# Inverse spreads by exp(-log/2) on ScalarE, row scaling on GpSimd, and another order inside the attention steps

## The edit

The inverse spread is no longer a power on GpSimd. ScalarE takes the logarithm of variance plus epsilon and then the exponential of minus half of it, for A and C apart, and the C result goes straight into the staged rows. The entering rows are scaled by GpSimd, with one product of 128x512 in place of four activations of ScalarE, put between the two halves of a group's scatter. The gate of the two experts was a hyperbolic tangent on ScalarE; it is now an exponential on ScalarE, with the quotient (e-1)/(e+1) formed on VectorE. The table of ScalarE that holds logarithm and exponential is loaded by hand ahead of each graph layer. In a step VectorE does the softmax weights before places, logits, routing and scores, and TensorE transposes weights and entering rows before logits and ranks.

```diff
-            def spreads(l, i):
...
-                pool.tensor_tensor(ve[:, c], mv[:, :, :, :].rearrange("p k g v -> p (k g) v")[:, c, 1],
-                                   eps[:, l, c], ALU.add).then_inc(sem("var_eps"), 1)
-                after(pool, "var_eps", e)
-                pool.tensor_tensor(rstd[e % 2][:, c], ve[:, c], neghalf[:, c], ALU.pow).then_inc(sem("rstd"), 1)
...
-                    pool.tensor_copy(stag[s][:, :, RS], rstd[e % 2][:, G:]).then_inc(sem("rstdC"), 1)
-                    pool.iota(stag[s][:, :, ID].bitcast(I32), pattern=[[P, G]], base=T * (i - 5),
-                              channel_multiplier=1).then_inc(sem("ids"), 1)
+            def scaled(n):
+                pool.wait_ge(sem(f"x_in{n % NX}"), 16 * (n // NX + 1))
+                after(pool, "rstdA", n)
+                after(pool, "tx_ps", n - 1)
+                pool.tensor_tensor(xs_[:, :, :], xb[n % NX][:, :, :], rstd[n % 2][:, :].unsqueeze(2).broadcast_to([P, G, P]),
+                                   ALU.mult).then_inc(sem("xn_g"), 1)
+
+            def identities(n):
+
+                if n >= NS:
+                    pool.wait_ge(sem(f"scattered{n % NS}"), 16 * G * (n // NS))
+                pool.iota(stag[n % NS][:, :, ID].bitcast(I32), pattern=[[P, G]], base=T * (n % NG),
+                          channel_multiplier=1).then_inc(sem("ids"), 1)
...
@@ GpSimd, a scatter
                 after(pool, "ids", n)
+                after(pool, "rstdC", n)
@@ GpSimd, the loop of a layer
-                    if i < NG + 5:
-                        spreads(l, i)
+                    if 5 <= i < NG + 5:
+                        identities(l * NG + i - 5)
                     if i in leave:
                         scatter(l * NG + leave[i], 0)
+                    if i < NG:
+                        scaled(l * NG + i)
+                    if i in leave:
                         scatter(l * NG + leave[i], 1)
@@ VectorE, moments
-                if k == "A":
-                    after(dve, "var_eps", l * (NG + 5) + g - 1)
-                elif n:
-                    after(dve, "var_eps", l * (NG + 5) + g + 4 if g else NG + 4)
+                after(dve, f"log{k}", n - 1)
@@ VectorE, gates of the first layer
-                dve.tensor_tensor(ka[:, 0:w], k1[:, 0:w], k2[:, 0:w], ALU.max)
+                after(dve, "eg", b - 1)
+                dve.tensor_tensor(hd[:, 0:w], mb[:, 0:w], ma[:, 0:w], ALU.subtract).then_inc(sem("hd"), 1)
...
-                after(dve, "th", b - 1)
-                link(dve.tensor_tensor(hd[:, 0:w], ma[:, 0:w], mb[:, 0:w], ALU.subtract))
-                dve.scalar_tensor_tensor(hd[:, 0:w], sd[:, 0:w], 0.5, hd[:, 0:w], ALU.subtract, ALU.mult).then_inc(sem("hd"), 1)
+                link(dve.tensor_tensor(ka[:, 0:w], k1[:, 0:w], k2[:, 0:w], ALU.max))
...
-                    after(dve, "th", b)
+                    after(dve, "eg", b)
+                    link(dve.tensor_scalar(ga[:, 0:w], eg[:, 0:w], 1.0, None, ALU.add))
+                    link(dve.reciprocal(gb[:, 0:w], ga[:, 0:w]))
+                    link(dve.scalar_tensor_tensor(ga[:, 0:w], eg[:, 0:w], 1.0, gb[:, 0:w], ALU.subtract, ALU.mult))
+                    link(dve.scalar_tensor_tensor(gb[:, 0:w], sd[:, 0:w], 0.5, ga[:, 0:w], ALU.subtract, ALU.mult))
...
@@ VectorE, the loop of a layer
+                    if 0 <= i - 2 < NG:
+                        weights(n - 2)
                     if i in PART[l][3]:
                         places(PART[l][3][i])
...
                     if 0 <= i - 1 < NG:
                         scores(n - 1)
-                    if 0 <= i - 2 < NG:
-                        weights(n - 2)
@@ ScalarE
+            act.preload_act_table_set("natural_log_exp_and_others")
...
-                        act.activation(th[:, 0:ORDER[b][1] * G], hd[:, 0:ORDER[b][1] * G], ACT.Tanh).then_inc(sem("th"), 1)
+                        act.activation(eg[:, 0:ORDER[b][1] * G], hd[:, 0:ORDER[b][1] * G], ACT.Exp).then_inc(sem("eg"), 1)
...
+                    if i < NG:
+                        after(act, "momentsA", n)
+                        if n == 0:
+                            act.wait_ge(sem("iotas"), 1)
+                        after(act, "rstdA", n - 1)
+                        act.activation(lv[:, 0, :], mv[:, 0, :, 1], ACT.Ln, bias=eps[:, 0:1]).then_inc(sem("logA"), 1)
+                    if 0 <= i - 5 < NG:
+                        after(act, "momentsC", n - 5)
+                        after(act, "rstdC", n - 6)
+                        act.activation(lv[:, 1, :], mv[:, 1, :, 1], ACT.Ln, bias=eps[:, 1 - l:2 - l]).then_inc(sem("logC"), 1)
+                    if i < NG:
+                        after(act, "logA", n)
+                        after(act, "xn_g", n - 2)
+                        act.activation(rstd[n % 2][:, :], lv[:, 0, :], ACT.Exp, scale=-0.5).then_inc(sem("rstdA"), 1)
                     if 0 <= i - 5 < NG:
                         after(act, "x1_ps", n - 5)
                         after(act, "lg_ps", n - 6)
                         act.activation(x1T[:, :], XP[:, :], ACT.Copy).then_inc(sem("x1T"), 1)
-                    if i < NG:
-                        act.wait_ge(sem(f"x_in{n % NX}"), 16 * (n // NX + 1))
-                        after(act, "rstd", l * (NG + 5) + i)
-                        after(act, "tx_ps", n - 1)
-                        for q in range(G):
-                            last = act.activation(xs_[:, q, :], xb[n % NX][:, q, :], ACT.Copy, scale=rstd[(l * (NG + 5) + i) % 2][:, q:q + 1])
-                        last.then_inc(sem("xn_g"), 1)
+                    if 0 <= i - 5 < NG:
+                        after(act, "logC", n - 5)
+                        act.activation(stag[(n - 5) % NS][:, :, RS], lv[:, 1, :], ACT.Exp, scale=-0.5).then_inc(sem("rstdC"), 1)
...
+            act.preload_act_table_set("natural_log_exp_and_others")
             graph_layer(1)
@@ TensorE, the loop of a layer, moved from behind logits and ranks to ahead of them
+                    if 0 <= i - 2 < NG:
+                        after(pe, "pm", n - 2)
+                        after(pe, "x1T", min(n - 5, l * NG + NG - 1) if i >= 5 else l * NG - 1)
+                        turn(XP, pm, "pt_ps")
+                    if i < NG:
+                        after(pe, "xn_g", n)
+                        after(pe, "xT", n - 1)
+                        turn(TP, xs_, "tx_ps")
                     if l == 0 and i in (1, 2):
                         routing_weights(i - 1)
                         first_bias(i - 1)
```

More of the change, by code:

```diff
@@ L106, in program @@
         cmat = sb("cmat", [P, P])
-        eps = sb("eps", [P, 2, 2 * G])
-        neghalf = sb("neghalf", [P, 2 * G])
+        eps = sb("eps", [P, 2])
         mask = [sb(f"mask{l}", [P, P], BF16) for l in range(2)]
@@ L150, in program @@
         mv = sb("mv", [P, 2, G, 2])
-        ve = sb("ve", [P, 2 * G])
-        rstd = [sb(f"rstd{s}", [P, 2 * G]) for s in range(2)]
+        lv = sb("lv", [P, 2, G])
+        rstd = [sb(f"rstd{s}", [P, G]) for s in range(2)]
         hg = [sb(f"hg{s}", [P, T]) for s in range(3)]
@@ L175, in program @@
         hd = sb("hd", [P, RB])
-        th = sb("th", [P, RB])
+        eg = sb("eg", [P, RB])
+        ga = sb("ga", [P, RB])
+        gb = sb("gb", [P, RB])
         ka = sb("ka", [P, RB])
@@ L382, in _ @@
                                pattern=[[-1, P]], channel_multiplier=1).then_inc(sem("ident"), 1)
[L383 to L386, removed]
+            pool.memset(eps[:, 0:1], EPS)
+            pool.memset(eps[:, 1:2], EPS * EPS / (1.0 + EPS))
             pool.iota(revi[:, :], pattern=[[-1, E1]], base=E1, channel_multiplier=0)
@@ L398, in _ @@
             pool.memset(pad[:, ID:ID + 1].bitcast(I32), NOWHERE).then_inc(sem("pad"), 1)
-            def spreads(l, i):
-                n = l * NG + i
-                e = l * (NG + 5) + i
-                c = slice(0 if i < NG else G, 2 * G if i >= 5 else G)
-                if i < NG:
[L406 to L411, removed]
-                pool.tensor_tensor(ve[:, c], mv[:, :, :, :].rearrange("p k g v -> p (k g) v")[:, c, 1],
-                                   eps[:, l, c], ALU.add).then_inc(sem("var_eps"), 1)
-                after(pool, "var_eps", e)
-                pool.tensor_tensor(rstd[e % 2][:, c], ve[:, c], neghalf[:, c], ALU.pow).then_inc(sem("rstd"), 1)
[L416 to L421, removed]
-                    pool.tensor_copy(stag[s][:, :, RS], rstd[e % 2][:, G:]).then_inc(sem("rstdC"), 1)
-                    pool.iota(stag[s][:, :, ID].bitcast(I32), pattern=[[P, G]], base=T * (i - 5),
-                              channel_multiplier=1).then_inc(sem("ids"), 1)
+            def scaled(n):
[9 more added lines that the diff above has]
+                          channel_multiplier=1).then_inc(sem("ids"), 1)
             def scatter(n, half):
@@ L684, in places @@
                 if l == 0:
-                    after(dve, "th", b)
+                    after(dve, "eg", b)
```

(7 more changed lines are left out.)

## What the kernel has to compute

```python
def _layernorm(x, axis=-1, eps=1e-05):
    m = jnp.mean(x, axis=axis, keepdims=True)
    v = jnp.var(x, axis=axis, keepdims=True)
    return (x - m) / jnp.sqrt(v + eps)
...
    # graph block (first layer: slope 0.2, elu at the end; second: slope 0.01, relu at the end)
    h = jnp.matmul(x, W)
    s1 = jnp.einsum('bnf,f->bn', h, a1)
    s2 = jnp.einsum('bnf,f->bn', h, a2)
    e = jax.nn.leaky_relu(s1[:, :, None] + s2[:, None, :], negative_slope=alpha)
    attention = jnp.where(adj[None, :, :] > 0, e, NEG_BIG)
    attention = jax.nn.softmax(attention, axis=-1)
    h_prime = jnp.matmul(attention, h)
    return jax.nn.elu(h_prime)
...
    # experts of the first layer: 8 experts, the best two weighted by a softmax of their two logits
    logits = jnp.einsum('bsd,de->bse', xn, Wr) + br
    top_vals, top_idx = jax.lax.top_k(logits, K)
    w = jax.nn.softmax(top_vals, axis=-1)
...
    # experts of the second layer: 32 experts, the best one alone
    idx = jnp.argmax(logits, axis=-1)
...
    x = x + _L0_gnn_ref(_layernorm(x, axis=-1), adj, L0_gnn_W, L0_gnn_a)
    x = x + _L0_ffn_ref(_layernorm(x, axis=-1), ...)
    x = x + _L1_gnn_ref(_layernorm(x, axis=-1), adj, L1_gnn_W, L1_gnn_a)
    x = x + _L1_ffn_ref(_layernorm(x, axis=-1), ...)
```

## The kernel as it stood

| | |
|---|---|
| time, median of 3 runs | 1305.08 us (1302.74 to 1306.39) |
| profiled execution, its own time | 1300.48 us |
| span of its trace | 1298.6 us |
| TensorE (PE) busy | 1013.0 us, 78% |
| VectorE (DVE) busy | 721.6 us, 56% |
| ScalarE (ACT) busy | 690.9 us, 53% |
| GpSimd (POOL) busy | 736.9 us, 57% |

### One profiled run, no edit

One profiled execution on the slowest core, in us unless ns is written; L12 is line 12 of the kernel. 1 busy time (PEld: TensorE's weight loads), 2 busy tenths in 40 slices (PEclk: granted clock), 3 DMA queues, 4 the chain that ended last, 5 costly groups with the idle time before them and its releaser, 6 DMA issues.

```text
span 1298.6 us, 27039 instructions
## 1 busy us (share of the span) xinstructions
PE 1013.0 (78%) x7093; PEld 878.8 (68%) x7093; DVE 721.6 (56%) x3197; ACT 690.9 (53%) x2248; POOL 736.9 (57%) x866
## 2 busy tenths in 40 slices
PE   4788888874079999999996798898883187788874
PEld 3566777763069999999995677776772165565653
DVE  5578999988135555555553498888885022222211
ACT  2789989882035555555553787777770022222221
POOL 3146478877624444444444147777877256666666
PEclk9899999996579999999998999989985555555555
DMA  9033332341366666666663012212212445454550
GB/s 186 14 103 123 108 100 67 89 94 47 93 170 186 188 184 182 187 186 186 178 185 98 9 46 73 67 62 63 66 37 65 115 130 133 130 132 132 141 133 19
DMA packets 173476, 146.43 MB, mean 113 GB/s; under 512 B 29010, under 2 KB 144572, under 8 KB 173328
## 3 DMA queue, kind: packets, MB, share of 16 engines
q1 hardware_dynamic: 151024, 108.66, 32.4%
q0 software_dynamic: 18272, 34.15, 7.7%
q10 hardware_dynamic: 4032, 1.89, 0.5%
HBM read 96.27 MB, written 52.17 MB: 114 GB/s over the span
## 4 chain that ended last, share of the span: by engine, by line
PE 40%; issue 20%; DVE 14%; SPq 12%; ACT 5%; POOL 4%; another core or an unknown queue 3%; DMA 2%; POOLq 0%; ACTq 0%; DVEq 0%
PE bank L1114 12%; PE bank L1099 11%; PE bank L990 4%; SPq L368 3%; SPq L371 3%; DVE pm L587 3%; PE bank L1020 2%; PE bank L1010 2%; SPq L285 2%; DVE nmax L611 2%; PE bank L1019 2%; POOL xs L433 2%; DVE stC L484 2%; PE bank L1111 1%
## 5 line engine op out<-in xcount | busy, mean ns | idle before, releaser
L433 POOL DMA_INDIRECT xs<-stag,dst x256 | 265.4, 1037 | 90.3 <-issue 88.3
L925 ACT ACTIVATE hT<-bank,wt 128x128 f32<-128x128 f32 x620 | 177.4, 368 | 174.4 <-issue 133.5
L454 POOL DMA_INDIRECT x2d<-ob,xi x155 | 152.3, 982 | 198.2 <-DVE ob L822 188.0
L461 POOL DMA_INDIRECT out<-oq,xq x160 | 161.0, 1006 | 117.6 <-DVE oq L838 71.5
L1114 PE MATMUL bank<-w2s,hT 128*128 x1240 | 189.7, 289 | 0.0
L1099 PE MATMUL bank<-xnT,wt 128*128 128x128 f32 x1240 | 166.3, 278 | 0.0
L1114 PEld LDWEIGHTS bank<-w2s,hT 128*128 128x128 f32 x1240 | 163.3, 192 | 3.9
L1099 PEld LDWEIGHTS bank<-xnT,wt 128*128 128x128 f32 x1240 | 153.0, 194 | 0.4 <-issue 0.2
L934 ACT ACTIVATE xnqT<-bank 128x512 f32<-128x512 f32 x40 | 23.9, 597 | 228.6 <-PE bank L990 94.7
L813 DVE COPY xnT<-bank 128x128 f32<-128x128 f32 x155 | 45.2, 292 | 152.4 <-issue 134.4
L838 DVE SCALAR_TENSOR_TENSOR oq<-bank,xq 128x512 f32<-128x512 f32 x40 | 27.7, 692 | 173.3 <-remote 87.1
(11 more groups left out here) (202 smaller groups left out, 2208.0 us busy)
## 6 DMA issues: line engine op xcount, KB each, us to landing
wt<-wpd SPq DMA_DIRECT2D x155, 258.0 KB
vq<-vpd SPq DMA_DIRECT2D x160, 80.5 KB
xq<-xs SPq DMA_DIRECT2D x160, 66.0 KB
xi<-xs SPq DMA_DIRECT2D x155, 66.0 KB
xb<-in_x SPq DMA_DIRECT2D x32, 256.0 KB
xb<-x2d SPq DMA_DIRECT2D x32, 256.0 KB
wpd<-w1c SPq DMA_DIRECT2D x56, 129.0 KB
xs<-stag,dst POOLq DMA_INDIRECT x256
```

The lines of the kernel that those rows point to most:

```text
L433: pool.indirect_dma_start(out=xs[l], out_offset=bass.IndirectOffsetOnAxis(ap=dst[b % ND][:, c:c + 1], axis=0), in_=stag[s][:, q, :], in_of ...
L454: pool.indirect_dma_start(out=x2d, out_offset=bass.IndirectOffsetOnAxis(ap=xi[t % NXI][:, ID:ID + 1].bitcast(U32), axis=0), in_=ob[t % NO] ...
L461: pool.indirect_dma_start(out=orow, out_offset=bass.IndirectOffsetOnAxis(ap=xq[j % NXQ][:, q, ID:ID + 1].bitcast(U32), axis=0), in_=oq[j % ...
L925: last = act.activation(hT[t % 2][:, j, :], HID[t % 2][:, j, :], ACT.Gelu, bias=wt[t % NW][:, c:c + 1])
```

## A guess before measuring

TensorE and VectorE were to bound both graph layers near 7.4 to 7.7 us a step; 0.3 us x 32 plus 0.6 us x 32 gave 29 us, hence 1276 us, 8 times in 10 within 1254 to 1297.

## On the chip

Run time went up by 3.6%.

The kernel became slower: 1352.14 us (1349.75 to 1355.60, 8 runs) against 1305.58 us before (8 runs), a ratio of 1.0365 (95% interval 1.0346 to 1.0384). The forecast was 1276 us.

The account below looks back on a forecast made before the run.

Parts of the forecast that it names:

- The step that failed: Second graph layer: GpSimd loses power, addition and copy (about 2.2 us), gets one product; its step falls to about 7.1 us.
- The term that could be checked: GpSimd: the one 128x512 product estimated at 1.2 us, from VectorE's 0.68 us for a sum of that size.
- The slower case that the forecast named: GpSimd's product takes 3 us or sits behind scatters; a step grows by 0.3 us, 1325 us in all; slower: chance 0.09.
- The gain in the second layer: Second graph layer, GpSimd fills the 8.0 us step: 0.6 us less in each of 32 steps.
- The gain in the first layer: First graph layer, about 8.0 us a step: 0.3 us less in each of 32 steps.
- the ring of scores, weights, transposition and copy: First layer: loop as long as the step, ScalarE waiting 0.6 us a step for transposed weights; weights ahead of scores open it.

## Looking back

### Why the prediction was wrong

**The main cause.** The change put the scaling of the entering rows, which the whole step hangs on, into GpSimd's program, as one product of 128x512 behind half a scatter, and that scatter waits for row numbers which VectorE makes only once a batch. In one step of the first layer the inverse spread was ready at 204.4 us and the product began at 210.0, after a 7.52 us wait of the scatter ahead of it; TensorE then idled 4.8 us. With the product moved ahead of the scatter, and all else of the change kept, the kernel took 1302.48 us, not 1352.14. That is the whole loss, within noise (ratio to the kernel before 0.9993, 0.9972 to 1.0015). The Trainium skill, page "PSUM — Partial Sum Buffer", section "Engine vs sequencer instructions", says that the queues of ScalarE, VectorE and GpSimd are strictly first in, first out; the trace agrees, as a ready product stood 5.6 us behind a scatter that was not.

**The step that failed.** The forecast added up what GpSimd loses and gets in a step (8.0 us down to about 7.1; its own terms give 7.0) and took that sum for its speed. The term that could be checked was good: the product was put at 1.2 us and took 1.05. But the sum says nothing of order, and it put the scatters' wait for row numbers at nothing. In the kernel before that wait was 0.5 us in all; in the change it was 154.5 us. Before, the power stood ahead of the scatters in GpSimd's program, so a scatter that waited for row numbers held back no work of its own step. Afterwards TensorE waited with it, and GpSimd was busy in only 20.70 of 40 us of the second layer, far from the 34 that TensorE and VectorE had before. The slower case that the forecast named, the product behind scatters, was the one that came, though it was priced at 1325 us, and the chance of 0.09 for a slower kernel was far too low: the order of the two halves stood in the diff.

**The product's price.** The Trainium skill, page "GPSIMD Engine Reference", section "3.1 Elementwise — side-by-side cycle accounting", has about 2.6 cycles an element at 1.2 GHz for such a two-input operation, an estimate of 1.11 us for 512 elements; the trace shows 1.05 us in the median.

**The gain in the second layer came, though not all of it for the reason given.** It was forecast at 19 us, from a shorter step of GpSimd. With the product ahead of the scatter the second layer took 311.8 us against 331.2 before, 19.4 us less, at 7.71 us a step in its second half where 7.4 to 7.7 had been forecast. But the new orders of VectorE and TensorE alone, in the kernel before, already took 8.2 us off that layer by the trace (323.0 us), where the forecast had nothing from them. No run has the product ahead of the scatter with the old orders, so how much of the 19.4 us GpSimd's shorter step gave is open, and that the sizes match is in part luck.

**The gain in the first layer was not.** It was forecast at 10 us, from opening the ring of scores, weights, transposition and copy. The new orders alone, in the kernel before, took 1305.16 us, ratio 1.0018 (0.9998 to 1.0038): nothing gained that can be measured, and by the trace the first layer was 7.4 us longer. The ring did open, as ScalarE's wait for the transposed weights fell from 12.5 to 1.0 us over 20 steps, but ScalarE then waited 13.1 us ahead of its scaling. So the forecast took a wait for the limit of the step. VectorE, busy 29 of 32 us of that layer before, left little room; that this is why was not run. With the product ahead of the scatter the first layer still took 24 us more than before. About 10 us of that is a stretch at its end in which TensorE starts nothing while GpSimd scatters without a break; with idle products put between those scatters in the change as it is, that stretch was gone and the layer ended 9.7 us sooner. The other 14 us lie in the steps: about 9 in the first sixteen, 9.71 us each against 9.12, and the rest in the second half, 8.51 against 8.15. In that second half they are not the queue: with every scatter a step later, waits for row numbers nearly gone, one step in four still took 11.3 us or more. There VectorE is at work without pause, TensorE, busy 1.61 of 4 us, waits for it, and its granted clock drops to the lower level (0.50) for some 4 us. Why this costs more than in the kernel before, where the clock of the same steps stayed at 0.97 (140 to 290 us; 0.89 with the product ahead), stays open. The new orders are one candidate: with them alone the clock of these steps was 0.93 and the layer 7.4 us longer. VectorE's four added gate operations a batch are another, which was not run.

**What the old work on GpSimd had hidden.** The forecast counted the power, 1.7 us a step, as pure cost. It also kept the scatters apart. With the scaling on ScalarE and nothing left between the scatters the kernel took 1392.50 us; with an idle 1.05 us product between the halves of every group's scatter it took 1305.82 on another chip; the ratio to the kernel before fell from 1.0700 to 0.9905 (0.9868 to 0.9941), so that kernel was about 1% faster than the one before. At the end of the first layer the kernel before has no power left between its scatters, 32 of them in a row, and there a chain of small instructions of VectorE took 30.2 us, against 10.1 with the idle products.

### What to carry to other kernels

Before work moves to another engine, look at what stands ahead of it in that engine's program and what that waits for; an engine's busy share says how much fits in, not when it comes. Put what the next engine waits for ahead of anything that may wait. Work that is taken off an engine may have been a break that something else needed, so look at what it now does back to back.

### What was not expected of the hardware

Sixteen scatters of GpSimd in a row, about 1.27 us apart, came with stretches of 13.7 to 14.8 us in which TensorE started nothing. What it waited for, a copy of ScalarE, itself started 16 us after the transposition that it copies was done by the records (191.5 against 175.6 us). VectorE is held up too: in a row of 32 scatters its small instructions, of 0.16 us and each waiting for the one before, started 1.40 us apart, while with a product between the scatters five of them took 1.00 us. Rows of eight scatters came with no stretch above 4.5 us. One product of 1.05 us between the halves of each scatter of four removed the stretches inside the steps and 91 us of the span (1391.7 to 1300.5 us). The mechanism was not found.
